# Five engines' lists re-ordered inside one attention unit of a four-layer network

## The chip, the cores and the metric

The kernel runs on one core of a Trainium2 chip. A core has four engines that compute, each with its own instruction list that it works through in order: TensorE (PE in the profile, its weight loads PEld), VectorE (DVE), ScalarE (ACT) and GpSimd (POOL). SyncE (SP) issues DMAs. Engines wait for each other through semaphores: a waiting instruction holds up everything behind it on its own engine. The metric is the device time of one execution in microseconds; the kernel before takes 1901.28 us (median of 3 runs, 1901.27 to 1905.9).

## The reference

Four layers run one after the other on 2 x 1024 tokens of width 128, each an attention-like block and a feed-forward block, each with a layer norm before it and a residual sum after it. Only the first block, the attention of layer 0, is changed. In its essence it computes:

```python
sim  = einsum('bhid,bhjd->bhij', q, k)                 # 16 heads of 64, causal mask
attn = softmax(sim)
out  = einsum('bhij,bhjd->bhid', attn, v)
adj  = clip(attn + eye, 0, 1); deg = adj.sum(-1)       # graph from the attention
feats = v
for l in range(2):
    h = (adj @ (feats @ gnn_w[l] + gnn_b[l])) / deg
    feats = gelu(h + feats)
out = out + feats @ lin_w + lin_b
return layer_norm(out @ Wo, gamma_out)
```

## The kernel before, in words

The function `l0_attention` cuts the block into 16 units: two batches times eight pairs of heads. A unit's number is u while its scores are made and g when its aggregations are made, one unit later: the body for unit g finishes g and starts u = g + 1. `for_units` runs `first`, then per batch a body, a hardware loop of six bodies, one more body, and a tail with the output product and a layer norm. All engines run the same skeleton with lists written by hand. So the order in each `body` and `scores` function is the schedule.

What matters for the change, in the order of time within a body:

- PE: `attend(g, 0)` (L706 with tile `VH`) sums values with the attention weights for the first half of the rows. `composite(u)` (L638) multiplies Wv with the first graph weight into the bank `tr[0]`; it waits for `turned_act` at g * 10 + 6, which is the copy of turn 10 of unit g out of that bank by ACT. `turn(g, n)` (L697) transposes attention tiles into `tr[n % 2]`. `project` (L647 to L649) makes Q in `ring[0]` and K in `ring[1]`, each product in three parts of split precision. Behind the Q projection PE waits for `comp_hi` and `comp_lo`.
- ACT: `keep_comp` (L469) copies the composite as its high part, and `keep_hi` (L460) Q and K; `turn_out` (L501) copies the even turns, `second_share` (L496) scales one head's attention weights for the last two row tiles, `keep_ua` (L512) and `keep_ut` (L506) keep the aggregate, `exps` (L490) are the exponentials.
- DVE: `composite_lo` (L917) makes the low part of the composite (`comp_lo`), `keep_q_lo` (L921) and `keep_k_lo` (L925) those of Q and K; `own_share` (L958, eight instructions) reads the diagonal of the weights, `own_factors` (L967 to L969) makes the factors from it; `turn_out` (L951) copies the odd turns; `row_low` (L933, L936, L939) is the row maximum of a piece of scores, `row_share` (L946) the reciprocal of a row tile's sum.
- POOL: `shares` (L372) scales the attention weights of a row tile, after `row_share` and before its turn; `out2` (L404) sums for the second graph layer.

A unit has 12 pieces of scores (numbers 0 to 11) and 20 turns (0 to 19); turns 0 to 10 lie in the score stage, 11 to 19 in the following body.

Of the kernel before, what the change touches and what calls it, by code (L numbers as in the profile page):

```python
# [176 lines left out]
def l0_attention(nc, d, x, xnT, ident, norm):  # L177

    with ExitStack() as ctx:
# [277 lines left out]
        def _(act):  # L457
# [77 lines left out]
            def scores(u, g, prev):  # L535
                more, second, third = u is not None, g is not None, prev is not None
                if more:
                    act.activation(spare[:, :], one[:, 0:1], ACT.Exp)
                    exps(u, 0)
                    exps(u, 1)  # L540
                if second:
                    keep_u2(g, 0)
                if more:
                    exps(u, 2)
                    exps(u, 3)
                    turn_out(u, 0)
                    exps(u, 4)
                    exps(u, 5)
                    turn_out(u, 2)
                    exps(u, 6)  # L550
                    exps(u, 7)
                if third:
                    keep_gl(g, 0)
                if more:
                    turn_out(u, 4)
                    turn_out(u, 6)
                    exps(u, 8)
                    exps(u, 9)
                if second:
                    keep_u2(g, 1)  # L560
                if third:
                    keep_gl(g, 1)
                if more:
                    turn_out(u, 8)
                    weights_hi(u + 1)
                    second_share(u, 6)
                    exps(u, 10)
                    exps(u, 11)
                    turn_out(u, 10)
                    second_share(u, 7)  # L570
                if second:
                    keep_ua(g)

# [13 lines left out]

            def body(g, prev, nb):
                u, more, third = g + 1, nb is not None, prev is not None
                keep_ut(g, 0)  # L590
                if more:
                    keep_comp(u)
                    keep_hi(ring[0], QH, q_ready, q_hi, SCALE0, u)
                turn_out(g, 12)
                turn_out(g, 14)
                if more:
                    keep_hi(ring[1], KH, k_ready, k_hi, 1.0, u)
                turn_out(g, 16)
                turn_out(g, 18)
                if third:  # L600
                    gelu2(g, 0)
                    gelu2(g, 1)
                gelu1(g, 0)
                keep_ut(g, 1)
                if more:
                    keep_v(u, 0)
                if third:
                    keep_ft(g, 0)
                if more:
                    keep_v(u, 1)  # L610
                if third:
                    keep_ft(g, 1)
                gelu1(g, 1)
                scores(u if more else None, g, prev)
# [16 lines left out]
        def _(pe):  # L631
# [147 lines left out]
            def scores(u, g, prev):  # L779

                more, two, three = u is not None, g is not None, prev is not None
                if more:
                    score(u, 0, 1)
                if two:
                    second(g, 0, *range(4))
                if more:
                    score(u, 2, 3)
                    turn(u, 0, prev=prev)
                if two:
                    second(g, 1, 0, 1)  # L790
                if more:
                    turn(u, 1, prev=prev)
                    score(u, 4, 5)
                    turn(u, 2, 3)
                if two:
                    second(g, 1, 2, 3, 4)
                if more:
                    score(u, 6)
                if two:
                    second(g, 1, 5)  # L800
                if more:
                    score(u, 7)
                if three:
                    pe.wait_ge(s1a_done, g * 2 + 2)
                    mix(g, 0)
                if more:
                    turn(u, 4, 5)
                if two:
                    second(g, 1, 6)
                if more:  # L810
                    score(u, 8, 9)
                if two:
                    second(g, 1, 7)
                if more:
                    turn(u, 6)
                if three:
                    mix(g, 1)
                if more:
                    turn(u, 7, 8)
                    score(u, 10, 11)  # L820
                if two:
                    product2(g, prev, 0)
                if more:
                    turn(u, 9, 10)
                if two:
                    product2(g, prev, 1)
# [10 lines left out]
            def body(g, prev, nb):  # L837
                u, more, third = g + 1, nb is not None, prev is not None
                if not third:
                    wait(pe, ft_kept, g * 2)  # L840
                attend(g, 0)
                if more:
                    pe.wait_ge(turned_act, g * NK + 6)
                    composite(u)
                turn(g, 11)
                if more:
                    pe.wait_ge(exp_done, g * NEXP + (NEXP - 2))
                    if not third:
                        wait(pe, y_kept, 2 * (g // PAIRS))
                    project(u, ring[0], 0, nb, q_ready)  # L850
                    pe.wait_ge(comp_hi, u + 1)
                    pe.wait_ge(comp_lo, u + 1)
                turn(g, 12, 13)
                if more:
                    pe.wait_ge(exp_done, (g + 1) * NEXP)
                    project(u, ring[1], 1, nb, k_ready)
                turn(g, 14, 15, 16, 17)
                product1(g, 0)
                turn(g, 18, 19)
                if more:  # L860
                    values(u, nb, 0)
                attend(g, 1)
                if third:
                    turn_f(g, 0)
                product1(g, 1)
                if third:
                    turn_f(g, 1)
                if more:
                    values(u, nb, 1)
                scores(u if more else None, g, prev)  # L870

            def out_tiles(first, last, *tiles):
# [36 lines left out]
        def _(dve):  # L909
# [83 lines left out]
            def scores(u, g):  # L993
                more, second = u is not None, g is not None
                if more:
                    row_low(u, 0, 1)
                if second:
                    set_own(g, 1)
                if more:
                    row_share(u, 0)  # L1000
                    row_share(u, 1)
                    row_low(u, 2)
                    row_low(u, 3)
                    row_share(u, 2)
                    turn_out(u, 1)
                    row_low(u, 4)
                    row_share(u, 3)
                    row_low(u, 5)
                    turn_out(u, 3)
                    row_low(u, 6)  # L1010
                    row_share(u, 4)
                    row_low(u, 7)
                    turn_out(u, 5)
                    row_low(u, 8)
                    row_share(u, 5)
                    row_low(u, 9)
                    turn_out(u, 7)
                    row_low(u, 10)
                    row_share(u, 6)
                    row_low(u, 11)  # L1020
                if second:
                    out2(g, 0)
                if more:
                    turn_out(u, 9)
                    row_share(u, 7)
                if second:
                    out2(g, 1)
# [6 lines left out]

            def body(g, prev, nb):
                u, more = g + 1, nb is not None
                own_share(g, 0)
                own_factors(g, 0)
                if more:
                    composite_lo(u)  # L1040
                turn_out(g, 11)
                turn_out(g, 13)
                if more:
                    keep_q_lo(u)
                turn_out(g, 15)
                turn_out(g, 17)
                turn_out(g, 19)
                if more:
                    keep_k_lo(u)
                own_share(g, 1)  # L1050
                own_factors(g, 1)
                out1(g, 0)
                set_own(g, 0)
                out1(g, 1)
                scores(u if more else None, g)
# [2213 lines left out]
```

## Time and profile before

| | us |
|---|---|
| median of 3 runs | 1901.28 |
| the profiled execution | 1901.28 |
| its span | 1899.5 |
| composite of the first body to that of the last (PE L638, 75.57 to 880.52) | 804.95 |

The span begins at the first instruction that the profile shows and ends at the last. The L0 attention fills about the first half of the span; its 15 bodies with a following unit start with PE's L638 at 75.57, 128.65, 184.81, 239.70, 294.61, 349.48, 405.64, 462.00, 537.55, 597.63, 654.98, 711.30, 767.67, 824.01 and 880.52 us. In the timeline rows used below, a row shows the start, the length, the engine, the line and the tiles; square brackets give idle time of the engine before it and what ended that. Two instructions in a row on one engine overlap a little in such rows.

### The profile page before, as it was taken

Reading aid. Unit: us, or ns where it says so; the run is one execution under the profiler, and the core shown is the slowest. Engines: PE = TensorE matmul, PEld = TensorE weight load, DVE = VectorE, ACT = ScalarE, POOL = GpSimd, SP = SyncE. Lnnn points to the kernel's source line nnn. Section 1 sums busy time; section 2 is a strip of 40 time slices with the busy share of each in tenths; the row PEclk is TensorE's granted clock in tenths of the full one; section 3 lists DMA queues with packets and bytes.
Section 4 is the critical chain, followed back from the end, with each engine's and each line's share of the span. In section 5 each row is a group of like instructions: output and inputs, shape, how many; then the busy total and the mean of one; then the engine's idle time right before and its main releaser. Section 6 shows DMA issues by size and latency. Waiting matters only on the chain. (4 is left out here: it accounts for less than half of the span.)

```text
span 1899.5 us, 26892 instructions
## 1 busy us (share of the span) xinstructions
PE 1440.9 (76%) x8265; PEld 922.4 (49%) x8265; DVE 1236.0 (65%) x2921; ACT 912.5 (48%) x1871; POOL 791.0 (42%) x565
## 2 busy tenths in 40 slices
PE   2788998888988898888885896955339466767676
PEld 2455555555565555555562564634327322222466
DVE  4667666666556666666638643567653589999744
ACT  2666666666735675665634521322102175545234
POOL 1455555455515554445520010000014209999445
PEclk8999999999999999999997875977559778989868
DMA  1000000000000000000000000000701212322112
GB/s 55 7 7 6 0 6 6 6 6 6 1 6 7 7 0 6 6 6 6 0 1 13 7 1 7 17 15 2 221 13 33 66 44 89 105 87 85 47 48 84
DMA packets 42752, 53.71 MB, mean 28 GB/s; under 512 B 8561, under 2 KB 30218, under 8 KB 42418
## 3 DMA queue, kind: packets, MB, share of 16 engines
q1 hardware_dynamic: 39922, 47.10, 8.0%
q0 software_dynamic: 2752, 5.65, 1.2%
q8 instruction: 39, 0.64, 0.1%
q14 instruction: 39, 0.32, 0.1%
HBM read 43.08 MB, written 9.26 MB: 28 GB/s over the span
## 5 line engine op out<-in xcount | busy, mean ns | idle before, releaser
L372 POOL TENSOR_TENSOR l0a_A<-l0a_A,l0a_share 128x1024 f32<-128x1024 f32 (+6 forms) x128 | 218.8, 1710 | 180.6 <-DVE l0a_share L946 180.4
L490 ACT ACTIVATE l0a_A<-l0a_ring,l0a_low 128x512 f32<-128x512 f32 (+3 forms) x384 | 217.9, 578 | 102.0 <-DVE l0a_low L939 84.6
L697 PE MATMUL l0a_tr<-main_ident,l0a_A 128*128 128x128 f32 x1152 | 172.9, 290 | 61.4 <-DVE l0a_WL L917 37.4
L697 PEld LDWEIGHTS l0a_tr<-main_ident,l0a_A 128*128 128x128 f32 x1152 | 138.5, 149 | 105.7 <-issue 95.6
L936 DVE TENSOR_REDUCE l0a_low_part<-l0a_ring 128x2 f32<-128x1024 f32 (+3 forms) x128 | 130.5, 1021 | 87.9 <-PE l0a_ring L676 86.7
L951 DVE COPY l0a_E<-l0a_tr 128x512 f32<-128x512 f32 (+1 forms) x160 | 101.6, 635 | 113.8 <-PE l0a_tr L697 113.7
L2875 PE MATMUL mx_ysum<-mx_hst,main_ident 128*128 128x512 f32 x256 | 131.8, 648 | 41.2 <-POOL mx_hst L2994 33.5
L3009 POOL TENSOR_TENSOR mx_dBu<-mx_XI,mx_BB 128x1024 f32<-128x1024 f32 x64 | 139.5, 2208 | 48.8 <-DVE mx_DT L3049 48.8
L501 ACT ACTIVATE l0a_E<-l0a_tr 128x512 f32<-128x512 f32 (+1 forms) x160 | 89.9, 562 | 130.9 <-PE l0a_tr L697 130.9
L706 PE MATMUL l0a_agg<-l0a_E,l0a_F 128*64 128x512 f32 (+3 forms) x768 | 144.4, 498 | 0.7 <-ACT l0a_U L516 0.7
L2978 ACT ACTIVATE mx_dA<-mx_DT,mx_A 128x512 f32<-128x512 f32 x128 | 88.3, 690 | 96.0 <-DVE mx_hst L3097 95.9
L706 PE MATMUL l0a_agg<-l0a_E,l0a_VH 128*64 128x512 f32 (+3 forms) x768 | 130.9, 490 | 0.8 <-ACT l0a_E L501 0.8
L378 POOL TENSOR_TENSOR l0a_T<-l0a_VW,l0a_small 128x512 f32<-128x512 f32 x32 | 33.4, 1043 | 207.8 <-DVE l0a_small L969 207.8
L676 PE MATMUL l0a_ring<-l0a_KH,l0a_QH 64*128 64x512 f32 (+3 forms) x384 | 83.6, 432 | 34.8 <-ACT l0a_A L490 26.1
L2875 PEld LDWEIGHTS mx_ysum<-mx_hst,main_ident 128*128 128x128 f32 x256 | 50.9, 206 | 106.4 <-POOL mx_hst L2994 51.7
L958 DVE SCALAR_TENSOR_TENSOR l0a_scrap<-l0a_E,main_ident 128x128 f32<-128x128 f32 x256 | 96.6, 438 | 0.5 <-DVE l0a_scrap L958 0.2
L165 PE MATMUL n_turned<-main_ident,n_xn 128*128 128x128 f32 x96 | 25.8, 455 | 91.7 <-DVE n_xn L135 91.7
L706 PEld LDWEIGHTS l0a_agg<-l0a_E,l0a_VH 128*64 128x64 f32 x768 | 52.7, 137 | 75.5 <-issue 65.9
L3097 DVE TENSOR_TENSOR_SCAN mx_hst<-mx_dA,mx_hst,mx_dBu 128x512 f32<-128x512 f32 x64 | 81.9, 1279 | 4.0 <-DVE mx_hst L3097 0.5
L676 PEld LDWEIGHTS l0a_ring<-l0a_KH,l0a_QH 64*128 64x128 f32 x384 | 36.0, 184 | 94.2 <-ACT l0a_A L490 67.4
L3097 DVE TENSOR_TENSOR_SCAN mx_hst<-mx_dA,mx_dBu 128x512 f32<-128x512 f32 x64 | 76.8, 1199 | 2.5 <-PE mx_ysum L2875 2.5
L706 PEld LDWEIGHTS l0a_agg<-l0a_E,l0a_F 128*64 128x64 f32 x768 | 46.8, 136 | 63.9 <-issue 57.4
(508 smaller groups left out, 3563.6 us busy)
## 6 DMA issues: line engine op xcount, KB each, us to landing
mx_BB<-mx_brows SPq DMA_DIRECT2D x32, 512.0 KB, 3.6
l0a_wp<-in_wqkv SPq DMA_DIRECT2D x17, 192.0 KB
moe_rows<-moe_XR SPq DMA_DIRECT2D x2, 1032.0 KB
moe_Wg<-in_f_wg SPq DMA_DIRECT2D x8, 256.0 KB, 5.6
moe_Wu<-in_f_wu SPq DMA_DIRECT2D x8, 256.0 KB, 5.7
moe_Wd<-in_f_wd SPq DMA_DIRECT2D x8, 256.0 KB, 5.9
moe_Y<-rt_zeros SPq DMA_DIRECT2D x2, 1024.0 KB, 10.6
e_back<-moe_Y SPq DMA_DIRECT2D x8, 256.0 KB, 4.4
```

Of the source, the lines that this page charges most:

```text
L372: pool.tensor_tensor(a, a, spread(share[:, it, 0:heads], [P, heads, w]), ALU.mult).then_inc(shared, 1)
L490: act.activation(A[:, it % 3, h, c0:c0 + n], pair(k % 2)[:, h, 0:n], ACT.Exp, bias=low[:, it, h:h + 1], accum_out=s).then_inc(exp_done, 1)
L501: act.activation(dst, src, ACT.Copy).then_inc(turned_act, 1)
L676: mm = pe.matmul(out[:, h, 0:c1 - c0], a[hi(h), it * P:(it + 1) * P], b[hi(h), c0:c1], start=a is QH and b is KH, stop=a is QL and c1 <= i ...
L697: mm = pe.transpose(tr[n % 2][:, at:at + P], A[:, it % 3, h, t * P:(t + 1) * P], ident[:, :])
L706: mm = pe.matmul(agg[cols, lo - 512 * c:512], feats[:, jt, cols], E[:, h, at + lo:at + top], start=(jt == 0), stop=(jt == 4 * c + 3), skip ...
L936: dve.tensor_reduce(low_part[:, it - 4, :, r], src, AX_X, ALU.max, negate=True).then_inc(low_part_done, 1)
L951: dve.tensor_copy(dst, src).then_inc(turned_dve, 1)
L958: dve.scalar_tensor_tensor(scrap[:, h, :], E[:, h, ecol[it]:ecol[it] + P], 1.0, ident[:, :], ALU.mult, ALU.mult, accum_out=own[:, it, h:h ...
L2875: mm = pe.matmul(ysum[h][:, c * 512:(c + 1) * 512], ident[:, :], hst[:, k % DEEP, c * 512:(c + 1) * 512], start=(n == 0), stop=(n == NS - ...
L3009: pool.tensor_tensor(dBu[:, k % DEEP, :], du_of(h, b), BB[:, q % 3, :], ALU.mult).then_inc(dBu_ready, 1)
L3097: dve.tensor_tensor_scan(hst[:, k % DEEP, half], dA[:, half], dBu[:, k % DEEP, half], hst[:, k % DEEP, 511:512] if c else 0.0, ALU.mult, A ...
```

## The change

Eight places of the hand-written lists are re-ordered; no instruction is added or removed. The diff:

```diff
--- before.py
+++ after.py
@@ -566,8 +566,8 @@
                     second_share(u, 6)
                     exps(u, 10)
                     exps(u, 11)
+                    second_share(u, 7)
                     turn_out(u, 10)
-                    second_share(u, 7)
                 if second:
                     keep_ua(g)
 
@@ -587,14 +587,15 @@
 
             def body(g, prev, nb):
                 u, more, third = g + 1, nb is not None, prev is not None
+                if more:
+                    keep_comp(u)
                 keep_ut(g, 0)
                 if more:
-                    keep_comp(u)
                     keep_hi(ring[0], QH, q_ready, q_hi, SCALE0, u)
                 turn_out(g, 12)
+                if more:
+                    keep_hi(ring[1], KH, k_ready, k_hi, 1.0, u)
                 turn_out(g, 14)
-                if more:
-                    keep_hi(ring[1], KH, k_ready, k_hi, 1.0, u)
                 turn_out(g, 16)
                 turn_out(g, 18)
                 if third:
@@ -785,11 +786,10 @@
                     second(g, 0, *range(4))
                 if more:
                     score(u, 2, 3)
-                    turn(u, 0, prev=prev)
+                    turn(u, 0, 1, prev=prev)
                 if two:
                     second(g, 1, 0, 1)
                 if more:
-                    turn(u, 1, prev=prev)
                     score(u, 4, 5)
                     turn(u, 2, 3)
                 if two:
@@ -838,10 +838,10 @@
                 u, more, third = g + 1, nb is not None, prev is not None
                 if not third:
                     wait(pe, ft_kept, g * 2)
-                attend(g, 0)
                 if more:
                     pe.wait_ge(turned_act, g * NK + 6)
                     composite(u)
+                attend(g, 0)
                 turn(g, 11)
                 if more:
                     pe.wait_ge(exp_done, g * NEXP + (NEXP - 2))
@@ -998,8 +998,8 @@
                     set_own(g, 1)
                 if more:
                     row_share(u, 0)
+                    row_low(u, 2)
                     row_share(u, 1)
-                    row_low(u, 2)
                     row_low(u, 3)
                     row_share(u, 2)
                     turn_out(u, 1)
@@ -1034,19 +1034,19 @@
 
             def body(g, prev, nb):
                 u, more = g + 1, nb is not None
+                if more:
+                    composite_lo(u)
                 own_share(g, 0)
                 own_factors(g, 0)
-                if more:
-                    composite_lo(u)
                 turn_out(g, 11)
                 turn_out(g, 13)
                 if more:
                     keep_q_lo(u)
                 turn_out(g, 15)
+                if more:
+                    keep_k_lo(u)
                 turn_out(g, 17)
                 turn_out(g, 19)
-                if more:
-                    keep_k_lo(u)
                 own_share(g, 1)
                 own_factors(g, 1)
                 out1(g, 0)
```

On PE at the head of a body (the loop's body, after the last product of unit g-1's second layer) stands before, with L706 the first aggregation, L637/L638 the composite:

```order
L43 REGISTER_ALU [waits l0a_turned_dve,l0a_turned_act]
L706 MATMUL l0a_agg<-l0a_E,l0a_VH 64x512 [waits l0a_u2_kept]
L706 MATMUL l0a_agg<-l0a_E,l0a_VH 64x512
L706 MATMUL l0a_agg<-l0a_E,l0a_VH 64x384 x2
L706 MATMUL l0a_agg<-l0a_E,l0a_VH 64x256 x2
L706 MATMUL l0a_agg<-l0a_E,l0a_VH 64x128 x2
L843 REGISTER_ALU
L637 ISA [waits l0a_turned_act]
L638 MATMUL l0a_tr<-l0a_gnn_lin,l0a_wvT 128x128 [waits l0a_w_in]
```

and now, with line numbers one or two higher in places:

```order
L638 ISA [waits l0a_turned_act]
L639 MATMUL l0a_tr<-l0a_gnn_lin,l0a_wvT 128x128 [waits l0a_w_in]
L313 REGISTER_ALU
L43 REGISTER_ALU [waits l0a_turned_dve,l0a_turned_act]
L707 MATMUL l0a_agg<-l0a_E,l0a_VH 64x512 [waits l0a_u2_kept]
L707 MATMUL l0a_agg<-l0a_E,l0a_VH 64x512
L707 MATMUL l0a_agg<-l0a_E,l0a_VH 64x384 x2
L707 MATMUL l0a_agg<-l0a_E,l0a_VH 64x256 x2
L707 MATMUL l0a_agg<-l0a_E,l0a_VH 64x128 x2
```

The composite with its wait for `turned_act` stands ahead of the aggregation.

On ACT, from the last exponentials of a unit over the loop's end into the next body, stands before (L501 `turn_out`, L496 `second_share`, L512 `keep_ua`, L506 `keep_ut`, L469 `keep_comp`, L460 `keep_hi` of Q and K; the names of semaphores that begin with n0 are numbers used again):

```order
L490 ACTIVATE l0a_A,l0a_total_part<-l0a_ring,l0a_low 128x512
L499 REGISTER_ALU
L501 ACTIVATE l0a_E<-l0a_tr 128x2x2x128 [waits l0a_turned]
L496 ACTIVATE l0a_A<-l0a_A,l0a_share 128x1024 [waits l0a_share_done]
L512 ACTIVATE l0a_UA<-l0a_UT 128x512 [waits l0a_ut_kept,l0a_ot_kept]
...
L506 ACTIVATE l0a_UT<-l0a_agg 128x512 [waits l0a_ua_kept,l0a_agg1_ready]
L469 ACTIVATE l0a_WH<-l0a_tr 128x128 [waits n0_kept]
L460 ACTIVATE l0a_QH<-l0a_ring 128x1024 [waits n0_root_ready]
L501 ACTIVATE l0a_E<-l0a_tr 128x2x2x128 [waits l0a_turned] x2
```

and now:

```order
L490 ACTIVATE l0a_A,l0a_total_part<-l0a_ring,l0a_low 128x512
L496 ACTIVATE l0a_A<-l0a_A,l0a_share 128x1024 [waits l0a_share_done]
L499 REGISTER_ALU
L501 ACTIVATE l0a_E<-l0a_tr 128x2x2x128 [waits l0a_turned]
L512 ACTIVATE l0a_UA<-l0a_UT 128x512 [waits l0a_ut_kept,l0a_ot_kept]
...
L469 ACTIVATE l0a_WH<-l0a_tr 128x128 [waits n0_kept]
L506 ACTIVATE l0a_UT<-l0a_agg 128x512 [waits l0a_ua_kept,l0a_agg1_ready]
L460 ACTIVATE l0a_QH<-l0a_ring 128x1024 [waits n0_root_ready]
L501 ACTIVATE l0a_E<-l0a_tr 128x2x2x128 [waits l0a_turned]
```

The share of 128x1024 stands ahead of turn 10's copy, the copy of the composite ahead of `keep_ut`, and K's high part ahead of turn 14's copy.

On DVE in the score stage, after `set_own` (L979), stands before:

```order
L979 COPY_PREDICATED l0a_E<-main_ident,l0a_one 128x2x128 x4
L946 RECIPROCAL l0a_share<-l0a_total 128x2 [waits l0a_exp_done] x2
L933 TENSOR_REDUCE l0a_low<-l0a_ring 128x2 [waits l0a_score_ready] x2
L946 RECIPROCAL l0a_share<-l0a_total 128x2 [waits l0a_exp_done]
L951 COPY l0a_E<-l0a_tr 128x2x2x128 [waits l0a_turned]
```

and now:

```order
L979 COPY_PREDICATED l0a_E<-main_ident,l0a_one 128x2x128 x4
L946 RECIPROCAL l0a_share<-l0a_total 128x2 [waits l0a_exp_done]
L933 TENSOR_REDUCE l0a_low<-l0a_ring 128x2 [waits l0a_score_ready]
L946 RECIPROCAL l0a_share<-l0a_total 128x2 [waits l0a_exp_done]
L933 TENSOR_REDUCE l0a_low<-l0a_ring 128x2 [waits l0a_score_ready]
L946 RECIPROCAL l0a_share<-l0a_total 128x2 [waits l0a_exp_done]
```

The maximum of piece 2 stands between the shares of row tiles 0 and 1. On PE in the same stage, behind score piece 3, stands before (L706 with `F` the second aggregation, L697 turns 0 and 1):

```order
L697 MATMUL l0a_tr<-main_ident,l0a_A 128x128 [waits l0a_turned_act,l0a_shared]
L697 MATMUL l0a_tr<-main_ident,l0a_A 128x128
L706 MATMUL l0a_agg<-l0a_E,l0a_F 64x512 [waits l0a_u2_kept]
L706 MATMUL l0a_agg<-l0a_E,l0a_F 64x512 x3
L697 MATMUL l0a_tr<-main_ident,l0a_A 128x128 [waits l0a_turned_dve,l0a_shared]
L697 MATMUL l0a_tr<-main_ident,l0a_A 128x128 x3
```

and now:

```order
L698 MATMUL l0a_tr<-main_ident,l0a_A 128x128 [waits l0a_turned_act,l0a_shared]
L698 MATMUL l0a_tr<-main_ident,l0a_A 128x128
L698 MATMUL l0a_tr<-main_ident,l0a_A 128x128 [waits l0a_turned_dve,l0a_shared]
L698 MATMUL l0a_tr<-main_ident,l0a_A 128x128 x3
L707 MATMUL l0a_agg<-l0a_E,l0a_F 64x512 [waits l0a_u2_kept]
L707 MATMUL l0a_agg<-l0a_E,l0a_F 64x512 x3
```

Turn 1 with its wait for `shared` stands ahead of four matmuls of the aggregation.

## Rows read from the trace of the kernel before

**Rows 1.** Waits of the L0 attention: waiter <- releaser: us, times, longest us.

```profile
PE l0a_tr L697 <- DVE l0a_WL L917: 37.4, 12, 3.3
```

**Rows 2.** Windows: us, then busy (x instructions) of five units, PEclk, DMA, GB/s.

```profile
236.40:249.70 13.30, 9.71 (x65) 7.21 (x66) 9.32 (x28) 8.63 (x17) 8.30 (x7) 1.00 0.07 20
...
402.40:417.00 14.60, 11.05 (x64) 8.40 (x65) 9.27 (x28) 8.49 (x17) 8.22 (x7) 0.88 0.07 18
```

**Rows 3.** Timeline, end of unit u=3, start of body g=3: start us, us, engine, instruction.

```profile
237.39 2.37 PE L706 MATMUL l0a_agg<-l0a_E,l0a_VH 128*64 128x512 f32 x16
...
238.28 0.61 ACT L501 ACTIVATE l0a_E<-l0a_tr 128x512 f32<-128x512 f32 x1
...
238.62 0.17 DVE L946 RECIPROCAL l0a_share<-l0a_total 128x2 f32<-128x2 f32 x1
...
238.82 1.15 ACT L496 ACTIVATE l0a_A<-l0a_A,l0a_share 128x1024 f32<-128x1024 f32 x1
...
239.18 1.89 POOL L372 TENSOR_TENSOR l0a_A<-l0a_A,l0a_share 128x1024 f32<-128x1024 f32 x1
...
239.29 1.93 DVE L958 SCALAR_TENSOR_TENSOR l0a_scrap<-l0a_E,main_ident 128x128 f32<-128x128 f32 x1
...
239.70 0.49 PE L638 MATMUL l0a_tr<-l0a_gnn_lin,l0a_wvT 128*128 128x128 f32 x2
...
239.88 1.14 ACT L512 ACTIVATE l0a_UA<-l0a_UT 128x512 f32<-128x512 f32 x2
...
240.38 0.48 PE L647 MATMUL l0a_ring<-l0a_XH,l0a_WH 128*128 128x512 f32 x1
...
241.04 1.33 POOL L404 TENSOR_TENSOR l0a_S<-l0a_S,l0a_F1B 128x512 f32<-128x512 f32 x1
...
241.16 1.36 DVE L958 SCALAR_TENSOR_TENSOR l0a_scrap<-l0a_E,main_ident 128x128 f32<-128x128 f32 x1
...
242.05 1.02 ACT L460 ACTIVATE l0a_QH<-l0a_ring 128x1024 fp32r<-128x1024 f32 x1 [0.18 <-PE l0a_ring L649]
...
242.45 0.28 DVE L958 SCALAR_TENSOR_TENSOR l0a_scrap<-l0a_E,main_ident 128x128 f32<-128x128 f32 x1
...
244.37 0.29 DVE L917 TENSOR_TENSOR l0a_WL<-l0a_tr,l0a_WH 128x128 fp32r<-128x128 f32 x1
...
245.14 1.06 PE L697 MATMUL l0a_tr<-main_ident,l0a_A 128*128 128x128 f32 x8 [3.12 <-DVE l0a_WL L917]
```

**Rows 4.** Timeline: the composite product of the first body, g=0.

```profile
75.57 0.49 PE L638 MATMUL l0a_tr<-l0a_gnn_lin,l0a_wvT 128*128 128x128 f32 x2 [1.68 <-ACT l0a_E L501]
```

**Rows 5.** Timeline of body g=3 around the K projection.

```profile
245.96 0.48 PE L647 MATMUL l0a_ring<-l0a_XH,l0a_WH 128*128 128x512 f32 x1
...
247.44 0.81 PE L697 MATMUL l0a_tr<-main_ident,l0a_A 128*128 128x128 f32 x6
...
248.07 0.60 ACT L501 ACTIVATE l0a_E<-l0a_tr 128x512 f32<-128x512 f32 x1 [1.67 <-PE l0a_tr L697]
...
248.56 1.02 ACT L460 ACTIVATE l0a_KH<-l0a_ring 128x1024 fp32r<-128x1024 f32 x1
...
248.72 1.09 PE L697 MATMUL l0a_tr<-main_ident,l0a_A 128*128 128x128 f32 x8 [0.47 <-ACT l0a_E L501]
```

**Rows 6.** Timeline of the score stage of u=4, around pieces 2 to 4.

```profile
267.75 0.17 DVE L946 RECIPROCAL l0a_share<-l0a_total 128x2 f32<-128x2 f32 x1 [0.75 <-ACT l0a_A L490]
...
267.90 0.96 DVE L933 TENSOR_REDUCE l0a_low<-l0a_ring 128x2 f32<-128x768 f32 x1
...
268.00 1.04 POOL L372 TENSOR_TENSOR l0a_A<-l0a_A,l0a_share 128x512 f32<-128x512 f32 x1 [0.30 <-DVE l0a_share L946]
...
269.14 1.94 PE L706 MATMUL l0a_agg<-l0a_E,l0a_F 128*64 128x512 f32 x8
...
271.01 0.66 PE L697 MATMUL l0a_tr<-main_ident,l0a_A 128*128 128x128 f32 x4
...
271.60 0.50 PE L676 MATMUL l0a_ring<-l0a_KH,l0a_QH 64*128 64x512 f32 x2
```

More of the change, by code:

```diff
@@ L589, in body @@
                 u, more, third = g + 1, nb is not None, prev is not None
+                if more:
+                    keep_comp(u)
                 keep_ut(g, 0)
                 if more:
-                    keep_comp(u)
                     keep_hi(ring[0], QH, q_ready, q_hi, SCALE0, u)
                 turn_out(g, 12)
-                turn_out(g, 14)
                 if more:
                     keep_hi(ring[1], KH, k_ready, k_hi, 1.0, u)
+                turn_out(g, 14)
                 turn_out(g, 16)
```

## The prediction

> **What bounds the kernel now.** I read the busy shares first, then the waits of the L0 attention, then the timeline of one whole unit (body g=3 with scores u=4). Inside a unit TensorE is the engine that hardly pauses, so a pause of TensorE is what a new order can give or take. The largest one with a single cause is the wait of turn 12 (L697) for DVE's low part of the composite (L917): 37.4 us in 12 waits [rows 1], 3.12 us in the unit I follow, to 245.14 [rows 3]. Its cause: DVE reads the diagonal (L958) first, from 239.29, and the first two of its eight instructions take 1.93 and 1.36 us where later ones take 0.28. These two end when POOL's L372 (239.18 to 241.07) and L404 (241.04 to 242.37) end [rows 3]. So DVE is held up while POOL runs, and L917 comes only at 244.37.
>
> The clock is the second thing to see. The same stretch shows a granted clock of 1.00 (2.4 GHz) in 13.30 us, and of 0.88 in 14.60 us in a later unit, a mean over some time at 1.2 GHz, after the same pause [rows 2]. The starts of the bodies in the table's text are 54.9 us apart for g=2, 3, 4 and 56.2 to 57.4 apart for g=1, 5, 6 and 9 to 13: eight falls that cost 12.5 us together, 1.5 each. The intervals of g=7, 8 and 14 hold a batch's end; I count three more falls there.
>
> **The head of a body.** L638 moves ahead of the aggregation (L706), ACT's copy of it (L469) ahead of `keep_ut`, and DVE's L917 ahead of the diagonal. That takes away the wait above. But the composite needs bank `tr[0]`, which holds turn 10 until ACT has copied it. Before, that copy (238.28 to 238.89) lay behind the aggregation, 237.39 to 239.70, and cost nothing. Now ACT does the second share (L496) first. It can't start before its reciprocal, 238.62 + 0.17, so it stays at 238.82, and frees ACT 1.06 later (239.88 is where the next one started) [rows 3]. Turn 10's copy then runs 239.88 to 240.49. PE, free at 237.39, has nothing but the composite at its head, and behind it all else. It starts at 240.54, by the 0.05 us that lay between such a copy's end and the composite in the first body, where the wait already shows: 1.68 us idle for ACT's L501 [rows 4]. From there: composite 0.33, aggregation 2.31 (237.39 to 239.70), turn 11 0.35 (240.38 less 239.70 less 0.33), Q projection 1.48 as K's (245.96 to 247.44) [rows 3, 5]. Turn 12 starts at 240.54 + 4.47 = 245.01, against 245.14: **-0.13 us**. The pause of 3.1 us is not removed, it is moved.
>
> DVE must not be later for this. ACT copies the composite after `keep_ua`, at 241.5 to 241.8, DVE does L917 at 241.8 to 242.1, and then the diagonal. POOL's L404 ends at 242.37 as before, so one instruction is held up until 242.45 and seven follow at 0.213 each. Before, six followed from there, so L917's old place at 244.37 is reached 0.2 later, which is just the time L917 took there: turn 11's copy comes at 244.6 as before. Two ends: if the diagonal still took all of 239.29 to 244.37, turn 13 (245.0 + 0.46, unless held) would wait until 247.9, +2.4; if nothing held the composite, -3.1. I take the value worked out, since the first two lengths end with POOL's.
>
> L917 itself now runs while POOL's L404 does. If it were held until 242.37, DVE would be 0.3 later and turn 13 0.1 to 0.2 later, 2 us in all. I take it as not held; both ends stay in the range. The Trainium skill (SBUF — State Buffer, section on two separate sides) says that the pair of ports which VectorE and GpSimd share is an exclusive lock, wanted by VectorE instructions with two SBUF inputs; L917 reads one input from PSUM, so by it the 2 us don't come, and by a lock without that condition they would.
>
> **K's high part** moves ahead of turn 14's copy on ACT (and L925 forward on DVE, where there is room). K is projected from 245.83, 0.13 earlier, so it is ready at 245.83 + 1.67 = 247.50; 1.67 is what lay between Q's first matmul and L460 (240.38, 242.05). The copy holds ACT for 0.94 (1.02 less the overlap), turn 14's copy runs 248.44 to 249.04, and PE's turn 16, which waited for it until 248.72, starts at 249.09 [rows 3, 5]: +0.37 after the head's gain, so **+0.50** for this step. Ends: 0, if turn 14's copy were first anyway, and 1.0, the whole copy. DVE gains 0.8 us before the second diagonal, but PE's second aggregation of 5.8 us stands between that and anyone who waits.
>
> **Turn 1 and the share of row tile 1.** On DVE the maximum of piece 2 moves ahead of the share. It can't start earlier than 267.90, when score piece 2 is ready, so the share moves from 267.75 to 267.90 + 0.90 = 268.80. POOL's scaling follows 0.25 later and takes 1.04: 269.05 to 270.09, against 268.00 to 269.04. On PE turn 1, which needs it, moves from 271.01 to right behind turn 0, that is to 269.14. It must wait until 270.14. Then it takes 0.59 (271.01 to 271.60), the aggregation 1.87 (269.14 to 271.01), and score piece 4 starts at 272.60, not 271.60 [rows 6]: **+1.00**. Ends: 0, if the share came in time, and 1.1. Behind piece 4 stands the chain piece, maximum, exponential, next piece, and all of PE's list, so nothing there takes it up. In the first unit there is no aggregation between; turn 1 moves 1.0 later, but PE waits 0.4 for exponentials there: about +0.4.
>
> **The sum.** Bodies g=1 to 14: 14 x (-0.13 + 0.50) = +5.2. For g=8 DVE has a batch's layer norm ahead, and turn 13 waits for the same copy as before, so the same is taken. Body g=0 has no POOL sum and no `keep_ua`: its composite stood at 75.57 [rows 4] and moves by the share's 1.06 and its wait of 0.5, 1.6 later, while 2.3 of aggregation now lie behind it and the old pause (1.9) goes: about +1.9, and K's 0.5. Scores: 15 x 1.0 + 0.4 = +15.4. Together +23.0 us. The profiled execution took 1901.28, its span 1899.5 and 1.8 around it, and is the median itself: 1901.3 + 23.0 = **1924 us**, slower by 1.2%. The falls of the clock are taken as many as before.
>
> **Rivals.**
> - The clock. None of the 11 falls: -17, **1907**; four more: +6, 1930. For the first: the pauses lie elsewhere and the period changes. Against: the pause before the composite is again 3.1 us, and 0.3 us of pause comes 1.1 us ahead of it. The Trainium skill (TensorE: Matmul & The Clock Gate, What's actually happening) says that activity is judged in windows that run free of the kernel, so that the same pause may or may not be caught; by that the count can come out anywhere between these two. 14 in 100 for the lower.
> - The stall of turn 1 is taken up later in the unit: only +8, **1909**. For it: PE waits for exponentials before pieces 10 and 11. Against: those exponentials hang on piece 4. 12 in 100.
> - The other side: the wait for L917 goes and nothing comes in its place. That would be -37.4 [rows 1] with the +22 of the other two steps: **1886**, faster by 0.8%. It is decided at one point: whether turn 10's copy ends before 237.39, where PE comes free. The rows put it at 240.49; it would have to end by about 239.0, 1.5 earlier, for the heads of the bodies to outweigh the 22 us. 6 in 100.
> - The diagonal isn't freed from POOL and takes 5 us after L917: turn 13 waits 2.4 us in 13 bodies, +31 on top: **1955**. Against it stand the lengths in rows 3. 6 in 100.
>
> **How the numbers follow.** The forecast has 62 in 100 and a range of its own of 1914 to 1932 (2 us for L917, the ends of K's step over 14 bodies, four falls more). To leave out no more than 2 in 10 the range goes to 1904 to 1936, which holds the first two rivals. No change (within 0.3%, 5.7 us, about what a measurement of this kernel can tell) gets half of the clock rival and a third of the second, 11 in 100; faster 7; slower 82.
>
> **What would show it.** In the changed profile: PE's wait for DVE's L917 gone; in its place about 3 us before L639, released by ACT's L501, in some 14 bodies; the diagonal's instructions short but for one; 1 us of idle before turn 1 in the score stage, released by POOL's L372; turn 16 0.5 us later behind ACT's copy of K. Bodies 56.3 us apart at the full clock, 57.7 with a fall. The prediction is wrong if the bodies are closer than 55 at the full clock, if no pause stands ahead of the composite, or if turn 1 starts with no wait.

## The result and the profile after

The changed kernel takes 1935.74 us (median of 3 runs, 1934.78 to 1938.06) against 1901.28: a ratio of 1.0175, 95% interval 1.0148 to 1.0202. It is slower by 34.5 us where the forecast said 23.0; the time lies outside the forecast's own range of 1914 to 1932, and within the wider one of 1904 to 1936 by 0.3 us. The profiled execution took 1934.04, its span is 1932.3, so the trace holds +32.8 of it.

First I ask where in the span the time went. The first transpose of the layer norm behind the L0 attention starts in before at

```profile
1011.01 4.19 PE L165 MATMUL n_turned<-main_ident,n_xn 128*128 128x128 f32 x16 [17.51 <-DVE n_xn L135]
```

and in after at

```profile
1042.13 4.32 PE L165 MATMUL n_turned<-main_ident,n_xn 128*128 128x128 f32 x16 [17.09 <-DVE n_xn L135]
```

That is 31.1 us later: nearly all of the loss lies in the L0 attention, 1.7 behind it. The composites (now L639) start at 77.46, 135.03, 193.13, 251.22, 309.30, ..., 914.53; most bodies are 58.1 apart, against 54.9 or 56.3.

The waits of the L0 attention in after (waiter <- releaser: us, times, longest), from 71 to 1020 us:

```profile
PE l0a_tr L639 <- ACT l0a_E L501: 45.7, 14, 5.5
...
DVE l0a_WL L917 <- ACT l0a_WH L469: 33.2, 14, 2.9
...
PE l0a_tr L698 <- ACT l0a_E L501: 15.3, 18, 1.0
PE l0a_tr L698 <- POOL l0a_A L372: 14.3, 15, 1.0
```

The wait of [rows 1] is gone; in its place PE waits 45.7 us in 14 times for ACT's copy of turn 10. The fourth row is turn 1's new wait, 0.95 each in 15 units. Now the head of the same body g=3 as in [rows 3]:

```profile
246.96 1.13 PE L744 MATMUL l0a_prod<-l0a_gnn_lin,l0a_U 128*128 128x128 f32 x8 [0.31 <-DVE l0a_S L973]
...
249.25 0.17 DVE L946 RECIPROCAL l0a_share<-l0a_total 128x2 f32<-128x2 f32 x1
...
249.45 1.15 ACT L496 ACTIVATE l0a_A<-l0a_A,l0a_share 128x1024 f32<-128x1024 f32 x1 [0.43 <-DVE l0a_share L946]
...
250.50 0.58 ACT L501 ACTIVATE l0a_E<-l0a_tr 128x512 f32<-128x512 f32 x1
...
251.22 0.48 PE L639 MATMUL l0a_tr<-l0a_gnn_lin,l0a_wvT 128*128 128x128 f32 x2 [3.13 <-ACT l0a_E L501]
251.63 3.99 PE L707 MATMUL l0a_agg<-l0a_E,l0a_VH 128*64 128x512 f32 x16
251.64 1.28 POOL L404 TENSOR_TENSOR l0a_S<-l0a_S,l0a_F1B 128x512 f32<-128x512 f32 x1
...
252.31 0.29 DVE L917 TENSOR_TENSOR l0a_WL<-l0a_tr,l0a_WH 128x128 fp32r<-128x128 f32 x1 [2.32 <-ACT l0a_WH L469]
...
252.53 0.53 DVE L958 SCALAR_TENSOR_TENSOR l0a_scrap<-l0a_E,main_ident 128x128 f32<-128x128 f32 x1
...
253.00 0.28 DVE L958 SCALAR_TENSOR_TENSOR l0a_scrap<-l0a_E,main_ident 128x128 f32<-128x128 f32 x1
...
255.99 0.48 PE L648 MATMUL l0a_ring<-l0a_XH,l0a_WH 128*128 128x512 f32 x1
...
257.46 1.04 PE L698 MATMUL l0a_tr<-main_ident,l0a_A 128*128 128x128 f32 x8
```

The chain reads reciprocal, second share, copy of turn 10, composite, with a pause of 3.13 us on PE. The pause now lies before the aggregation, not behind the Q projection. Then the same 16 matmuls take 3.99 us where they took 2.37 [rows 3]. The windows say why (length, busy times, then the granted clock); the first is the pause, the second from the composite to a little behind the Q projection's start:

```profile
246.96:251.20 4.24, 1.13 (x8) 0.93 (x8) 1.36 (x4) 3.81 (x10) 4.24 (x4) 1.00 0.00 0
251.22:256.12 4.90, 4.90 (x23) 2.42 (x24) 2.79 (x20) 1.51 (x4) 2.53 (x3) 0.65 0.18 54
```

PE is busy for all of the second window at a mean granted clock of 0.65: most of it runs at 1.2 GHz. In 13 of the 15 bodies the composite lies 4.7 to 5.1 us before the Q projection; in the two without a fall it is 3.04 (g=8, where PE doesn't pause) and 3.13 (g=9, where the pause is 2.69).

Further down the body, K's part (g=3, as [rows 5]) and turn 1 (u=4, as [rows 6]):

```profile
259.93 1.02 ACT L460 ACTIVATE l0a_KH<-l0a_ring 128x1024 fp32r<-128x1024 f32 x1 [0.75 <-PE l0a_ring L650]
...
260.85 0.59 ACT L501 ACTIVATE l0a_E<-l0a_tr 128x512 f32<-128x512 f32 x1
...
280.68 0.96 DVE L933 TENSOR_REDUCE l0a_low<-l0a_ring 128x2 f32<-128x768 f32 x1 [0.90 <-PE l0a_ring L681]
...
281.56 0.15 DVE L946 RECIPROCAL l0a_share<-l0a_total 128x2 f32<-128x2 f32 x1
...
281.79 1.04 POOL L372 TENSOR_TENSOR l0a_A<-l0a_A,l0a_share 128x512 f32<-128x512 f32 x1 [1.31 <-DVE l0a_share L946]
...
282.96 0.65 PE L698 MATMUL l0a_tr<-main_ident,l0a_A 128*128 128x128 f32 x4 [0.97 <-POOL l0a_A L372]
283.54 1.94 PE L707 MATMUL l0a_agg<-l0a_E,l0a_F 128*64 128x512 f32 x8
```

The copy stands behind K's high part, and turn 16 (261.49, 0.95 idle) comes 4.03 us after turn 12, not 3.58: +0.45. In the score stage the share waits for the maximum of piece 2, POOL for the share, turn 1 for POOL: from piece 2 (279.64) to piece 4 (285.41) it is 5.77 us, where it was 4.74: +1.03. With +1.69 for the way from the second product to turn 12 (246.96 to 257.46, before 236.33 to 245.14), the body is 3.17 us longer, as 58.09 less 54.9 is.

### The profile page after: what moved, and what is told of

Same layout as the page of the kernel before. It is cut to its first block and busy times, and to the rows that moved or that the text cites. A ratio compares the mean times of both kernels' runs of the same rounds, so it can differ in the third digit from the quotient of the medians.

```text
span 1932.3 us, 26892 instructions
## 1 busy us (share of the span) xinstructions
PE 1452.7 (75%) x8265; PEld 921.2 (48%) x8265; DVE 1205.1 (62%) x2921; ACT 913.9 (47%) x1871; POOL 789.8 (41%) x565
## 5 line engine op out<-in xcount | busy, mean ns | idle before, releaser
L698 PE MATMUL l0a_tr<-main_ident,l0a_A 128*128 128x128 f32 x1152 | 166.9, 282 | 41.2 <-ACT l0a_E L501 15.3
L698 PEld LDWEIGHTS l0a_tr<-main_ident,l0a_A 128*128 128x128 f32 x1152 | 132.8, 144 | 75.0 <-issue 52.8
L707 PE MATMUL l0a_agg<-l0a_E,l0a_VH 128*64 128x512 f32 (+3 forms) x768 | 150.3, 547 | 0.8 <-ACT l0a_E L501 0.8
L501 ACT ACTIVATE l0a_E<-l0a_tr 128x512 f32<-128x512 f32 (+1 forms) x160 | 89.1, 557 | 59.9 <-PE l0a_tr L698 59.9
L2875 PEld LDWEIGHTS mx_ysum<-mx_hst,main_ident 128*128 128x128 f32 x256 | 51.1, 207 | 108.8 <-POOL mx_hst L2994 54.1
L707 PEld LDWEIGHTS l0a_agg<-l0a_E,l0a_VH 128*64 128x64 f32 x768 | 58.8, 153 | 88.6 <-issue 80.4
L933 DVE TENSOR_REDUCE l0a_low<-l0a_ring 128x2 f32<-128x256 f32 (+1 forms) x64 | 52.8, 825 | 49.8 <-PE l0a_ring L681 48.4
L707 PEld LDWEIGHTS l0a_agg<-l0a_E,l0a_F 128*64 128x64 f32 x768 | 46.8, 136 | 63.9 <-issue 57.4
```

Of the source, the lines that this page charges most:

```text
L501: act.activation(dst, src, ACT.Copy).then_inc(turned_act, 1)
L698: mm = pe.transpose(tr[n % 2][:, at:at + P], A[:, it % 3, h, t * P:(t + 1) * P], ident[:, :])
L707: mm = pe.matmul(agg[cols, lo - 512 * c:512], feats[:, jt, cols], E[:, h, at + lo:at + top], start=(jt == 0), stop=(jt == 4 * c + 3), skip ...
L2875: mm = pe.matmul(ysum[h][:, c * 512:(c + 1) * 512], ident[:, :], hst[:, k % DEEP, c * 512:(c + 1) * 512], start=(n == 0), stop=(n == NS - ...
```

## The experiments

Each was timed in rounds against the kernel before; ratios carry their 95% interval. Where bodies are said to be apart, it is from composite to composite.

**The parts alone.** The head of the body: composite first on PE, `keep_comp` first and the second share ahead of turn 10's copy on ACT, `composite_lo` first on DVE.

```diff
 # PE body                         # ACT scores            # DVE body
+composite(u)                      +second_share(u, 7)     +composite_lo(u)
 attend(g, 0)                       turn_out(u, 10)         own_share(g, 0)
-composite(u)                      -second_share(u, 7)      own_factors(g, 0)
                                                           -composite_lo(u)
```

> Only the head of a body is changed: composite ahead of the aggregation on TensorE, second share ahead of turn 10's copy and composite's copy ahead of keep_ut on ACT, L917 ahead of the diagonal on DVE. My theory (the pause is moved, and the clock now falls in all bodies): +11 to +14 us, to about 1914; a pause of 3.1 us before the composite and about 1.6 us more in each aggregation behind it. Rival (the clock has nothing to do with the head, the surplus comes from the other steps): +3 us, to 1904.

Measured: 1921.07 us, ratio 1.0113 (1.0088 to 1.0139), 7 us over the time expected. The pause of 3.1 us sits where it was foretold, but most falls of the clock behind it cost more than the 1.6 us expected. PE in one of its bodies (g=4), and the window from the composite to the Q projection:

```profile
304.09 0.79 PE L639 MATMUL l0a_tr<-l0a_gnn_lin,l0a_wvT 128*128 128x128 f32 x2 [3.13 <-ACT l0a_E L501]
304.81 4.54 PE L707 MATMUL l0a_agg<-l0a_E,l0a_VH 128*64 128x512 f32 x16
...
310.05 0.63 PE L648 MATMUL l0a_ring<-l0a_XH,l0a_WH 128*128 128x512 f32 x1
...
304.09:310.05 5.96, 5.96 (x23) 2.99 (x23) 2.74 (x20) 1.70 (x4) 3.51 (x4) 0.50 0.14 44
```

All of it runs at 1.2 GHz: 5.96 us for what takes 3.13 at full clock, 2.8 us more. In other bodies of this kernel the same stretch takes 4.55 to 5.95 us, so behind the same pause a fall costs 1.4 to 2.8 us; in the whole change it is 1.6 to 1.7.

K's part alone (`keep_hi` of K ahead of turn 14's copy on ACT, `keep_k_lo` ahead of turns 17 and 19 on DVE):

> Only K's high part ahead of turn 14's copy on ACT and L925 forward on DVE. My theory: turn 16 waits 0.5 us longer in each of 15 bodies, +7 us, to 1908. Rival (DVE's earlier L925 gives it back): 0.

Measured: 1908.19 us, ratio 1.0040 (1.0023 to 1.0058): +7, and turn 16 waits 0.95 us as in the whole change.

Turn 1 alone, on PE and DVE:

```diff
 # PE scores                       # DVE scores
-turn(u, 0, prev=prev)             row_share(u, 0)
+turn(u, 0, 1, prev=prev)         +row_low(u, 2)
 second(g, 1, 0, 1)                row_share(u, 1)
-turn(u, 1, prev=prev)            -row_low(u, 2)
```

> Only turn 1 forward on TensorE and the maximum of piece 2 ahead of the share of row tile 1 on DVE. My theory: 1.0 us of wait before turn 1 in 16 units, nothing takes it up: +15.4 us, to 1917. Rival (taken up before pieces 10 and 11): under +4.

Measured: 1918.33 us, ratio 1.0099 (1.0074 to 1.0124): +18.1, where +15.4 was expected.

Only PE's half of it, with DVE's order of before:

> Only turn 1 forward on TensorE; DVE's list as before. My theory: POOL has scaled row tile 1 by 269.04 in the followed unit, turn 1 could start at 269.14, so no wait: within 1 us of before. Rival (the place of turn 1 itself costs, not the share): +15 us as in the run with both.

Measured: 1900.17 us, ratio 1.0006 (0.9992 to 1.0020). Turn 1's new place costs nothing. It is the reciprocal behind the maximum that makes it late.

The three parts alone add up to 20.8 + 7.9 + 18.1 = 46.8 us over the before of their rounds (1900.26), the whole change to 34.5. So they are not to be added as they stand: each also shifts where the clock falls and for how long.

**The same with the pauses filled.** To take the clock out, PE does work that nobody reads in its pause: identity transposes into the aggregate's bank, which is rewritten right after.

```diff
 # the changed kernel, PE body     # the kernel before, PE body
+wait(pe, u2_kept, g * 2)           project(u, ring[0], 0, nb, q_ready)
+fill(24)                          +pe.wait_ge(ut_kept, g * 2 + 1)
 pe.wait_ge(turned_act, ...)       +fill(22)
 composite(u)                       pe.wait_ge(comp_hi, u + 1)
```

> The changed kernel with 24 transposes of the identity into the free aggregation bank in the pause before the composite, in 15 bodies; they take 2.8 us of the 3.1 and nobody reads them. My theory: the composite starts as before, the clock does not fall, the aggregation behind it takes 2.3 us, not 3.9: about 1.6 us less in each of 14 bodies, -23 us, to 1913. Rival (the aggregation is slow for another reason, such as its place behind the composite or what other engines do): 1936 and an aggregation of 3.9 us.

> The kernel before with 22 transposes of the identity into the free aggregation bank in the pause before turn 12, in 15 bodies (2.5 us of 3.1). My theory: no clock falls there, the 11 falls go and bodies are 54.9 us apart: -15 us, to 1886. Rival (the 56.3 us bodies have another cause): 1901.

Measured: after filled 1913.95 us, ratio 1.0072 (1.0043 to 1.0101); before filled 1883.65 us, ratio 0.9917 (0.9890 to 0.9944). The changed kernel filled, body g=3:

```profile
244.32 2.78 PE L643 MATMUL l0a_agg<-main_ident 128*128 128x128 f32 x24
247.62 0.48 PE L639 MATMUL l0a_tr<-l0a_gnn_lin,l0a_wvT 128*128 128x128 f32 x2 [0.52 <-ACT l0a_E L501]
248.03 2.37 PE L711 MATMUL l0a_agg<-l0a_E,l0a_VH 128*64 128x512 f32 x16
```

The composite still waits for the same copy, so the fill hides nothing of the order; but the aggregation is back at 2.37 us. Bodies are 56.46 apart (58.09 without the fill); in the filled kernel before they are 54.8 apart, but for the first two (54.1 and 54.0) and those at the batch's end. So two causes come apart. Without the falls at the heads the change costs 1913.95 - 1883.65 = 30.3 us by the medians, and 30.4 by the place where the layer norm starts (1022.18 and 991.81). A few falls are left in both: in body 0 of the changed kernel, and at the batch's end, where the output products take 19.87 us at a mean granted clock of 0.85 in after and 18.75 at 0.91 in before. And the falls cost nearly the same in both kernels: by that place 1011.01 - 991.81 = 19.2 us in before and 1042.13 - 1022.18 = 20.0 in after; by the medians 18.4 (against the before of the same rounds) and 21.8.

**The head without falls.** The first experiment with the fill of 24:

> The head of the body alone (composite first, its copy and its low part first, the second share ahead of turn 10's copy) with 24 identity transposes on PE between the last product and the composite, so that PE does not pause there. Theory: most of what the head alone cost is the clock; without falls the head costs over the filled kernel before (1883.7) only 0.14 us in a body, 1.9 in the first and 3 to 4 at the batch's ends: about 1891, bodies 54.9 to 55.0 apart, aggregation 2.37 us long. Rival: the head's own order costs (1.6 us a body as measured in the whole change): 1907 or more.

Measured: 1889.69 us, ratio 0.9944 (0.9926 to 0.9961), bodies 54.93 apart. It is 6.0 us over the filled kernel before, close to the 7 expected: of the 20.8 us that the head alone cost, 6 are its order, and the rest is that its falls cost more than those of before.

**The order of ACT's two instructions.** The share swap alone (ACT scores: `second_share(u, 7)` ahead of `turn_out(u, 10)`):

> The kernel before with ACT's second share ahead of turn 10's copy, and nothing else. Theory: inside a body it costs nothing, since the composite comes 0.84 us later (240.54 for 239.70) but turn 12 still waits for DVE's L917 behind the diagonal; it costs only where a batch ends, where the output product waits for the same copy: 1.6 us each, so +3 us, 1904, and the bodies as far apart as before. If instead the late copy is what costs in the bodies too, +0.8 in each, 1914. If the moved idle time changes where the clock falls: between -18 (no falls) and +6.

Measured: 1894.91 us, ratio 0.9976 (0.9960 to 0.9992). It is a little faster than before, so the expected number was missed by 9 us. The bodies cost nothing, as expected (54.9 apart). Of the two batch's ends, for which 1.6 us each was expected, only the first costs, and it costs 2.8 (first `UT` product of g=7 to that of g=8: 82.95 against 80.19). What came on top is fewer falls. PE's row of the composite and of turn 12 in g=3, and the window from the composite to the first `UT` product:

```profile
241.16 0.48 PE L638 MATMUL l0a_tr<-l0a_gnn_lin,l0a_wvT 128*128 128x128 f32 x2 [0.82 <-ACT l0a_E L501]
...
245.68 1.06 PE L697 MATMUL l0a_tr<-main_ident,l0a_A 128*128 128x128 f32 x8 [2.20 <-DVE l0a_WL L917]
...
241.16:250.19 9.03, 6.36 (x41) 5.23 (x41) 6.83 (x24) 4.86 (x9) 4.10 (x4) 1.00 0.10 29
```

One pause of 3.1 us has become 0.82 and 2.20, the same sum. Of the 12 body distances without a batch's end in them, 8 are longer by a fall in before and 2 in this kernel.

The head without the share swap, and the whole change without it:

> The head's change without the swap of the second share and turn 10's copy: the copy ends at 238.9 as before, so the composite starts 1.5 to 1.6 us earlier than with the swap. My theory: turn 12 at about 243.5, but turn 13 waits for turn 11's copy by DVE at 245.3, so 0.2 to 0.3 us per body are gained, and the pauses are shorter (1.5 and 1.1 us), so the clock falls less or not: -3 to -20 us, about 1888. Rival (the pause before the composite does not matter): as the head with the swap, about 1914.

> The whole change but for one of its eight places: ACT copies turn 10 ahead of the second share, as before. Theory: the pause before the composite shrinks from 3.1 to about 1.5 us and the clock falls in few bodies, as in the head alone with that order (1885.9); on top come K's part 14 x 0.45 and turn 1's 15 x 1.03: 1908, bodies 56.2 apart at the full clock. Rival: the pauses of 1.0 and 0.9 us that turn 1 and turn 16 bring are enough for the falls to come back in most bodies: 1920 to 1926.

Measured: 1885.89 us, ratio 0.9918 (0.9885 to 0.9951), and 1908.21 us, ratio 1.0038 (1.0023 to 1.0053). That one swapped pair is 27.5 of the 34.5 us. In the second kernel (g=13):

```profile
832.53 0.48 PE L639 MATMUL l0a_tr<-l0a_gnn_lin,l0a_wvT 128*128 128x128 f32 x2 [1.56 <-ACT l0a_E L501]
...
834.71 0.29 DVE L917 TENSOR_TENSOR l0a_WL<-l0a_tr,l0a_WH 128x128 fp32r<-128x128 f32 x1 [1.83 <-ACT l0a_WH L469]
...
838.97 0.63 PE L698 MATMUL l0a_tr<-main_ident,l0a_A 128*128 128x128 f32 x4 [1.22 <-DVE l0a_E L951]
```

The composite's pause is halved to 1.56, but the bodies are 56.2 to 56.5 apart, hardly closer than with the late copy and its pause filled (56.46). Five of the 15 heads still show the low clock (4.8 to 6.0 us from the composite to the Q projection, for 3.13); but for the first, such a body is only 0.3 us longer, as its wait at turn 13 is there in any case. What is won before the composite is given back at turn 13: DVE's copy of turn 11 stands behind the whole diagonal, which starts only after L917, and L917 waits for ACT, where `keep_ua` stands ahead of `keep_comp`. So the swap costs by its falls and at the batch's end; the order of the bodies has the diagonal as a second limit right behind it.

**An order that uses this.** PE's list of before. ACT keeps the composite ahead of `keep_ua` (moved into the next body, and into the tail at a batch's end), and DVE makes the composite's low part and copies turn 11 before it reads the diagonal. Beside what the lists below show, `keep_ua` gets other waits to fit its new place, and DVE copies turn 15 ahead of Q's low part.

```diff
 # ACT scores             # ACT body              # DVE body
 turn_out(u, 10)          +keep_comp(u)           +composite_lo(u)
 second_share(u, 7)       +keep_ua(g)             +turn_out(g, 11)
-keep_ua(g)                keep_ut(g, 0)            own_share(g, 0)
                          -keep_comp(u)           +turn_out(g, 13)
                           keep_hi(... Q)          own_factors(g, 0)
```

> The kernel before with another order of the head: TensorE's list as it was; ACT copies the composite before keep_ua; DVE does L917 and turn 11's copy first, then the diagonal, turn 13's copy, the factors, turn 15's copy, and Q's low part. My theory: turn 12 no longer waits for the diagonal and starts near 242.0 instead of 245.14; some 0.5 us come back later: -2.6 us in each of 14 bodies, and the clock's falls go with the pause: -50 us, about 1850. Rival (other waits take the place of the whole pause): 1895 to 1901.

Measured: 1834.00 us (1831.3 to 1835.76), ratio 0.9648 (0.9613 to 0.9683), 16 us better than expected. PE and DVE in g=4:

```profile
281.43 0.49 PE L640 MATMUL l0a_tr<-l0a_gnn_lin,l0a_wvT 128*128 128x128 f32 x2
...
282.11 0.48 PE L649 MATMUL l0a_ring<-l0a_XH,l0a_WH 128*128 128x512 f32 x1
...
282.27 0.29 DVE L919 TENSOR_TENSOR l0a_WL<-l0a_tr,l0a_WH 128x128 fp32r<-128x128 f32 x1 [1.16 <-ACT l0a_WH L469]
...
283.07 1.15 DVE L960 SCALAR_TENSOR_TENSOR l0a_scrap<-l0a_E,main_ident 128x128 f32<-128x128 f32 x1
...
283.59 1.03 PE L699 MATMUL l0a_tr<-main_ident,l0a_A 128*128 128x128 f32 x8
```

PE runs from the composite to turn 12 in 2.16 us with no pause in it, where it took 5.44 [rows 3]. Bodies are 51.58 apart, 3.3 closer than at full clock before (2.6 was expected), and none shows a fall. By the first transpose of the layer norm behind the attention (944.23) it is 66.8 us ahead of before: 19.2 for the falls (1011.01 less 991.81) and 47.6 for the order (991.81 less 944.23). How much of that each of the moves brings was not taken apart. This beats both kernels.

## Why the prediction came out as it did

The sign and the mechanism held, the size did not: +34.5 us against +23.0. That the time still lies in the wider range is luck: its upper end was left wider than the ends that the forecast worked out, and what filled it are the misses below, which it did not name. By the steps:

**The pause is moved, not removed.** Right: 45.7 us in 14 waits for L501, 3.13 in the body followed (predicted: 3.1). The composite comes 4.26 us after the second product, predicted 4.21. From there to turn 12 it is 4.62 us at full clock (head with fill: 764.83 to 769.45), predicted 4.47. This term was mis-sized, -0.13 for about +0.1 to +0.2. I had subtracted starts that lie close in a pipeline: 0.33 for the composite and 0.35 for turn 11, and with the aggregation behind the one and ahead of the other both take 0.41 (764.83 to 765.24 and 767.55 to 767.96).

**The diagonal freed from POOL.** Right: 0.53 us and then 0.28 each, where the first two took 1.93 and 1.36; L917 took 0.29 at 252.31, while POOL's L404 ran from 251.64 to 252.92. L958 at 252.53 was held, L917 was not. The Trainium skill (SBUF — State Buffer, the section on two separate sides) has a lock that VectorE wants for two SBUF inputs; the trace agrees with its condition, since L917 reads one input from PSUM, and the 2 us of the other reading did not come. That the diagonal would stay slow (1955) fell with it.

**K's part** +0.45 for +0.50, and **turn 1** +1.03 for +1.00, with all 15 waits: right. The experiment with PE's half shows that the wait is DVE's order alone. The rival that this stall is taken up later in the unit fell: with the pauses filled the whole change has its bodies 56.46 apart and the head alone 54.93, which is 1.53 more, about the 0.45 and the 1.03 together.

**The sum of the orders.** It came to 30.4 us where the terms gave 23.0. From the two filled kernels, by the place of the first `UT` product of each body: body 0 +3.90 where 0.4 + 1.9 + 0.5 = 2.8 was taken (its aggregation still took 4.07 us at the low clock), then 1.65 per body where 1.37 was taken, 13 times (+3.6), 4.37 from g=7 to g=8 (+3.0), and 0.65 from g=14 on where 1.0 was taken. The one from g=7 to g=8 is the step that was missing. I took g=8 "as the others" and looked at turn 13 only. But PE's output product at the batch's end (L876) waits for the copy of turn 10 too: `tail` has the wait for `turned_act` at n * 10 + 6 (L884 of before) as long as units follow, so at the first of the two batch's ends only. Before:

```profile
516.62 0.61 ACT L501 ACTIVATE l0a_E<-l0a_tr 128x512 f32<-128x512 f32 x1
...
517.32 3.36 PE L876 MATMUL l0a_ring<-l0a_wo,l0a_OT 128*128 128x128 f32 x28 [1.52 <-ACT l0a_A L490]
```

and after:

```profile
540.76 0.58 ACT L501 ACTIVATE l0a_E<-l0a_tr 128x512 f32<-128x512 f32 x1
...
541.44 4.99 PE L876 MATMUL l0a_ring<-l0a_wo,l0a_OT 128*128 128x128 f32 x28 [3.08 <-issue]
```

From the last product (514.67 and 537.22) it is 2.65 and 4.22 us, +1.57. The wait's releaser is not named in the second row, but L876 starts 0.10 us after the copy's end, as it does before (0.09). The 28 output products take 4.99 us for 3.36; the whole product of this batch takes 18.75 us at a mean granted clock of 0.91, for 18.00 at 1.00, so a part of the surplus here is the clock's. The share swap alone brings +2.8 at this place, with the same 18.75. The mistake was to follow the moved instruction only to the waiter in the loop's body and not to all that wait for its semaphore.

**The clock.** "As many falls as before" held nearly in its sum (19.2 and 20.0 us), but not in what it said. They are 13 at the heads of bodies, not 11, and they cost 1.63 each (58.09 less 56.46), not 1.5. With the pause ahead of the aggregation, PE works without a gap after it, so all of the time at 1.2 GHz falls on matmuls; before, the falls lay on transposes and projections between waits. That this makes the difference is likely, but no run shows it by itself. The rival without falls (1907) did not come. The Trainium skill (TensorE: Matmul & The Clock Gate, What's actually happening) has activity judged by windows that run free of the kernel; the runs agree in so far as the same pause of 3.13 us costs 1.63 us in one kernel and 1.4 to 2.8 in another, and the one before turn 12 in [rows 3] nothing in its unit.

**The other side** (1886) fell at the point named for it: the copy of turn 10 ended 3.1 us after PE came free.

So of the 11.5 us that the forecast lacked (34.46 less 23.0), 7.4 are what the filled kernels show (the batch's end with its slower product, body 0 with its slow aggregation, the composite's head and turn 11) and 0.75 the falls at the heads (19.95 less 19.20). The other 3.35 are 1.65 behind that attention and 1.7 between the difference of the profiled executions (32.76) and that of the medians. Behind the attention no kernel differs, and yet its length there goes from 888.5 us (before) to 890.4 (K's part alone) over the thirteen traces, 890.15 in after: the 1.65 us are no more than this scatter.

## What to carry to other kernels

- When an instruction that frees a bank or a semaphore is moved later, list every waiter on it, those outside the loop too; a release that lay hidden behind one long block of work becomes the critical one as soon as the wait is put ahead of that block.
- Where a pause of TensorE can't be removed, two short ones can cost less than one long one of the same sum (here 7 us over the whole kernel), and work that nobody needs put into it can pay; time a change with its pauses filled as well, to tell the order from the clock.
- If an engine waits behind a long group of small instructions on another (here the diagonal on DVE), move the awaited instruction on that engine first, and check whether the next one awaited still stands behind the group.

## What the runs showed of the hardware

A pause of 3.1 us in PE's list, once a body, was followed in most bodies by a stretch at 1.2 GHz. In after it begins a microsecond behind the pause (granted clock 1.00 from 251 to 252 us, 0.61 and 0.50 in the next two), in the head alone ahead of its end (0.77 from 303 to 304), and it costs 1.4 to 2.8 us. Filling the pause with 22 to 24 transposes (2.57 to 2.78 us of work that nobody reads) made the kernel before faster by 18 us and the changed one by 22. The same pause in two pieces of 0.82 and 2.20 us kept the clock at 1.00 in most bodies and gave 7 us over before, although the first batch's end costs 2.8 us more. Short pauses are no warrant, though: the whole change with the early copy has 1.56 us before the composite and still shows the low clock in five of 15 heads.
